# The first mixer's output product moved beside the second convolution, its normalisation given to ScalarE, and ScalarE's softmax parts of the attention layers issued some steps later

### Which function is being tuned?

```python
xn = _layernorm(x, axis=-1)
x = x + _L0_gnn_ref(xn, ...) + _L0_mix_ref(xn[None], Wqkv, Wout, bout)[0]   # convolutions; linear attention
x = x + _L0_ffn_ref(_layernorm(x, axis=-1)[None], gate_w, gate_b, ...)[0]   # top-1 gate, 8 experts
...
# _L0_mix_ref: out = q @ (k^T v) / n per head, then @ Wout^T + bout; q = x @ Wq^T
# gat_conv, twice in the second layer:
e = leaky_relu(es[src] + ed[dst]); m = segment_max(e, dst); p = exp(e - m[dst])
out = segment_sum(h[src] * (p / z[dst]), dst)
```

### What does the change do?

A new side, `MixProduct`, goes with the second convolution: per pass it copies one block of normalised rows to a staging tile, turns it (2 transposes), copies it (ACT), multiplies it by `k.mix` (2 matmuls) and writes the product over the block it came from (DVE). The middle stage loses those transposes and matmuls and adds the product for a whole group at a time; the 7 normalisations of a group move from DVE to ACT, behind the root. In the attention layers ACT's `exponentiate`, `keep` and `place` move from 9, 11 and 5 steps ahead of a chunk to 7, 6 and 3, and DVE's `loss` from its part 12 steps ahead to a part of its own 5 ahead.

```diff
+class MixProduct:
...
+    def sync(self, sp, s):
+        sp.sem_inc(s.turned, 1)
+        with self.nc.sync.Fori(0, NB) as i:
+            sp.wait_ge(s.turned, i + 1)
+            sp.dma_start(s.staged[:, :], s.xn[:, bass.ds(i, 1), :].rearrange("p a d -> p (a d)")).then_inc(s.stage_ready, 16)
...
+    def pe(self, pe, s, i, h):
+        first = isinstance(i, int)
+        if h == 0:
+            if not first:
+                pe.wait_ge(s.copied, i)
+            pe.wait_ge(s.stage_ready, 16 * i + 16)
+            for c in range(2):
+                last = self.nc.tensor.transpose(s.pt[:, c * P:(c + 1) * P], s.staged[:, c * P:(c + 1) * P], self.k.ident[:, :])
+            last.then_inc(s.turned, 1)
+            return
+        pe.wait_ge(s.copied, i + 1)
+        if not first:
+            pe.wait_ge(s.kept, i)
+        for c in range(2):
+            last = self.nc.tensor.matmul(s.po[:, 0:D], s.xt[:, c * P:(c + 1) * P], self.k.mix[:, c, :], start=(c == 0), stop=(c == 1))
+        last.then_inc(s.made, 1)
...
+    def act(self, act, s, i):
+        act.wait_ge(s.turned, i + 2)
+        act.wait_ge(s.made, i + 1)
+        self.nc.scalar.activation(s.xt[:, :], s.pt[:, 0:D], ACT.Copy).then_inc(s.copied, 1)
...
+    def scale(self, dve, s, i):
+        dve.wait_ge(s.made, i + 2)
+        self.nc.vector.tensor_copy(s.xn[:, bass.ds(i, 1), :], s.po[:, 0:D].unsqueeze(1)).then_inc(s.kept, 1)
...
@@ stage_mid
-                    for src, at in ((acc, 0), (rows, 2)) if kind == "row" else ((rows, 0),):
+                    for src, at in ((acc, 0),) if kind == "row" else ((rows, 0),):
...
-                    for at, rhs in ((0, w_sb), (2, k.mix)):
+                    for at, rhs in ((0, w_sb),):
...
+                    nc.vector.tensor_tensor(x, x, xn[:, g * CG:(g + 1) * CG, :], ALU.add).then_inc(v, c.one())
+                    dve.wait_ge(v, c.n)
                     for j in range(CG):
                         b = g * CG + j
                         dve.wait_ge(made, b + 1)
-                        nc.vector.tensor_tensor(x[:, j, :], po[:, b % PO, D:2 * D], x[:, j, :], ALU.add).then_inc(mixed, 1)
-                        dve.wait_ge(mixed, b + 1)
...
+                    if g:
+                        dve.wait_ge(normed, g * CG)
                     group_moments(nc, dve, v, c, stats, mean[:, :], var[:, :], t[:, :])
...
-                    for j in range(CG):
-                        b = g * CG + j
-                        nc.vector.tensor_scalar(xn[:, b, :], acc[:, b, 0:D], mean[:, j:j + 1], rstd[:, j:j + 1],
-                                                ALU.subtract, ALU.mult).then_inc(normed, 1)
+                    nc.vector.scalar_tensor_tensor(out=mean[:, :], in0=mean[:, :], scalar=-1.0, in1=rstd[:, :], op0=ALU.mult, op1=ALU.mult
+                                                   ).then_inc(normable, 1)
...
                         act.wait_ge(v, at_root[i])
                         nc.scalar.activation(dev[:, :], var[:, :], ACT.Sqrt).then_inc(rooted, 1)
+                        act.wait_ge(normable, i + 1)
+                        for j in range(CG):
+                            nc.scalar.activation(xn[:, i * CG + j, :], acc[:, i * CG + j, 0:D], ACT.Identity, scale=rstd[:, j:j + 1],
+                                                 bias=mean[:, j:j + 1]).then_inc(normed, 1)
@@ stage_gat, DVE
-                    if c:
-                        dve.wait_ge(kept_done, c)
-                        nc.vector.tensor_scalar(loss[:, c % 2, :], kept_share[:, :], -1.0, None, ALU.add).then_inc(loss_done, 1)
+
+                def take_loss(c):
+                    dve.wait_ge(kept_done, c)
+                    nc.vector.tensor_scalar(loss[:, c % 2, :], kept_share[:, :], -1.0, None, ALU.add).then_inc(loss_done, 1)
...
-                    for offset, part in ((-18, local_maxima), (-15, across_steps), (-12, shift_scores)):
+                    for offset, part in ((-18, local_maxima), (-15, across_steps), (-12, shift_scores), (-5, take_loss)):
@@ stage_gat, ACT
-                    for offset, part in ((-11, keep), (-9, exponentiate), (-5, place)):
+                    for offset, part in ((-7, exponentiate), (-6, keep), (-3, place)):
@@ gps_two_layers
-                stage_aggregate(nc, k, "conv1", table[1], acc, k.weight)
+                stage_aggregate(nc, k, "conv1", table[1], acc, k.weight, side=MixProduct(xn))
```

More of the change, by code:

```diff
@@ L433, in dve_end, with __init__, open, pe_start @@
                 v.tensor_scalar(self.k.dots[r, g, a * DH0:(a + 1) * DH0], s.dots[r, c:c + DH0], 1.0 / NODES, None, ALU.mult)
+class MixProduct:
+    def __init__(self, xn):
+        self.xn = xn
+    def open(self, nc, k, ctx):
+        self.nc, self.k = nc, k
+        sb, ps, sem = allocators(nc, ctx, "mixrow")
+        self.staged, self.xt = sb("staged", [P, D]), sb("xt", [P, D])
+        self.pt, self.po = ps("pt", [P, 512]), ps("po", [P, 512])
+        self.stage_ready, self.turned, self.copied, self.made, self.kept = (sem(n) for n in ("stage_ready", "turned", "copied", "made", "kept"))
+        return self
+    def sync(self, sp, s):
[3 more added lines that the diff above has]
+            sp.dma_start(s.staged[:, :], s.xn[:, bass.ds(i, 1), :].rearrange("p a d -> p (a d)")).then_inc(s.stage_ready, 16)
+    def pe_start(self, pe, s):
+        pe.sem_inc(s.made, 1)
+    def pe(self, pe, s, i, h):
[14 more added lines that the diff above has]
+        last.then_inc(s.made, 1)
+    def pe_end(self, pe, s):
+        pass
+    def act_start(self, act, s):
+        pass
+    def act(self, act, s, i):
+        act.wait_ge(s.turned, i + 2)
+        act.wait_ge(s.made, i + 1)
+        self.nc.scalar.activation(s.xt[:, :], s.pt[:, 0:D], ACT.Copy).then_inc(s.copied, 1)
+    def act_end(self, act, s):
+        pass
+    def dve_start(self, dve, s):
+        pass
+    def vary(self, dve, s, i):
+        pass
+    def scale(self, dve, s, i):
+        dve.wait_ge(s.made, i + 2)
+        self.nc.vector.tensor_copy(s.xn[:, bass.ds(i, 1), :], s.po[:, 0:D].unsqueeze(1)).then_inc(s.kept, 1)
+    def dve_end(self, dve, s):
+        pass
 RING = 4
@@ L983, in stage_mid @@
         xin = sb("xin", [P, 2, CG, D])
-        xt = sb("xt", [P, XT, 4 * P])
+        xt = sb("xt", [P, XT, 2 * P])
         xg = sb("xg", [P, XT, 2 * P])
@@ L1007, in stage_mid @@
         loaded, x_there, stored, numbered, sent = sem("loaded"), [sem("x_there0"), sem("x_there1")], sem("stored"), sem("numbered"), sem("sent")
-        turned, copied, made, finished, mixed = sem("turned"), sem("copied"), sem("made"), sem("finished"), sem("mixed")
+        turned, copied, made, finished, normable = sem("turned"), sem("copied"), sem("made"), sem("finished"), sem("normable")
         v, rooted, normed = sem("v"), sem("rooted"), sem("normed")
```

### Where does the old version spend its time?

The page is one execution under the profiler, slowest core; times in us unless marked ns, Lnnn a source line. Parts: engine busy times, 40 slices in busy tenths (PEclk is TensorE's granted clock), DMA queues, the critical chain, the costliest instruction groups (busy, mean ns, idle before and its releaser), DMA issues. The chain is left out here.

```text
span 6456.4 us, 81996 instructions
## 1 busy us (share of the span) xinstructions
PE 4490.9 (70%) x16388; PEld 3021.7 (47%) x16389; DVE 3890.2 (60%) x13154; ACT 2355.2 (36%) x8194; POOL 3615.6 (56%) x3642
## 2 busy tenths in 40 slices
PE   6577777555556686997377777775466666678898
PEld 4454555434444475665144444443244444434566
DVE  8655566555555664334577777776577778765110
ACT  3233333200000022222277777774355445533222
POOL 0477777477777722222667777745777777600232
PEclk7788888777777787998677777777677777788899
DMA  3333333333333332333744444423444444332221
GB/s 137 105 111 111 110 111 111 114 103 104 103 104 103 104 101 75 80 81 86 202 108 116 115 115 117 115 71 86 124 124 127 129 128 129 102 128 83 55 34 26
DMA packets 402467, 675.28 MB, mean 105 GB/s; under 512 B 87335, under 2 KB 285331, under 8 KB 400608
## 3 DMA queue, kind: packets, MB, share of 16 engines
q0 software_dynamic: 181552, 458.16, 27.1%
q1 hardware_dynamic: 204656, 205.41, 10.2%
q10 hardware_dynamic: 15936, 8.23, 0.6%
HBM read 557.34 MB, written 108.96 MB: 103 GB/s over the span
## 5 line engine op out<-in xcount | busy, mean ns | idle before, releaser
L1762 POOL DMA_INDIRECT gat_rows<-table,src_idx x1664 | 1653.5, 994 | 594.1 <-issue 448.6
L157 POOL DMA_INDIRECT conv_rows<-table,tile_src x1568 | 1501.3, 957 | 752.1 <-issue 468.5
L1825 PE MATMUL gat_bank<-gat_rows,gat_hot 128*128 128x264 f32 (+1 forms) x3328 | 1311.6, 532 | 559.6 <-DVE acc L1694 382.3
L191 PE MATMUL conv_part<-conv_rows,conv_hot 128*128 x3328 | 1096.6, 498 | 695.0 <-POOLq L150 609.8
L191 PEld LDWEIGHTS conv_part<-conv_rows,conv_hot 128*128 128x128 f32 x3328 | 825.7, 257 | 974.6 <-issue 815.4
L228 DVE TENSOR_TENSOR acc<-acc,conv_part 128x256 f32 x1664 | 701.2, 421 | 845.1 <-PE conv_part L191 720.4
L1825 PEld LDWEIGHTS gat_bank<-gat_rows,gat_hot 128*128 128x128 f32 x3328 | 749.1, 253 | 902.8 <-DVE acc L1694 584.1
L1869 ACT ACTIVATE gat_rows<-gat_rows 128x64 f32<-128x64 f32 (+1 forms) x4160 | 1164.2, 366 | 0.1
L1694 DVE TENSOR_TENSOR acc<-acc,gat_bank 128x264 f32 (+1 forms) x1664 | 702.9, 422 | 379.3 <-PE gat_bank L1825 220.8
L215 DVE TENSOR_SCALAR conv_hot<-iota,lane,weight 128x128 f32<-128x128 f32 x1664 | 448.6, 358 | 8.4 <-PEq L91 8.4
L1228 ACT ACTIVATE mid_xt<-mid_pt 128x512 f32<-128x512 f32 x49 | 29.1, 596 | 1089.3 <-PE mid_pt L1065 1089.2
(11 more groups left out here) (555 smaller groups left out, 6026.1 us busy)
## 6 DMA issues: line engine op xcount, KB each, us to landing
gat_rows<-table,src_idx POOLq DMA_INDIRECT x1664
conv_rows<-table,tile_src POOLq DMA_INDIRECT x1568, 2.8
experts_w<-in_L_ffn_w SPq DMA_DIRECT2D x16, 1024.0 KB, 10.8
table<-acc SPq DMA_DIRECT2D x14, 896.0 KB, 4.1
gat_rec<-record SPq DMA_DIRECT2D x52, 160.2 KB
experts_x<-slots SPq DMA_DIRECT2D x8, 1032.0 KB, 6.3
slots<-prep_zeros SPq DMA_DIRECT2D x8, 1024.0 KB, 17.1
experts_wd<-in_L_ffn_Wd SPq DMA_DIRECT2D x8, 1024.0 KB
```

What stands on the lines that cost most here:

```text
L157: nc.gpsimd.indirect_dma_start(out=rows[:, t % RINGT, :], out_offset=None, in_=table, in_offset=bass.IndirectOffsetOnAxis(ap=k.tile_src[:, ...
L191: nc.tensor.matmul(part[j % BANKS][:, 0:D], hot[:, h, j, :], rows[:, bass.ds(slots[j], 1), :].rearrange("p a d -> p (a d)"), start=True, s ...
L1762: nc.gpsimd.indirect_dma_start(out=rows[:, s % SLOTS, :], out_offset=None, in_=table, in_offset=bass.IndirectOffsetOnAxis(ap=k.src_idx[:, ...
L1825: nc.tensor.matmul(bank[s % BANKS][:, 0:ROW], hot[:, s // G % 2, s % G, :], rows[:, s % SLOTS, :], start=True, stop=True).then_inc(multipl ...
```

### How long did it take before?

| what | value |
|---|---|
| time, median of 3 (lowest to highest) | 6465.92 us (6450.89 to 6468.62) |
| the profiled execution's own time; its span | 6458.15 us; 6456.4 us |
| busy PE / DVE / ACT / POOL | 70% / 60% / 36% / 56% |
| GB/s in the slices of the first convolution (slices 3 to 7) | 111 110 111 111 (with a side), POOL 7 tenths |
| GB/s in the slices of the second convolution (slices 10 to 14) | 103 104 103 104 103 (without one), POOL 7 tenths |
| ACT busy in the two attention layers | 7 tenths in the first, 4 to 5 in the second |
| middle stage, about 2300 to 2490 us: PE / DVE / ACT busy of the 150 us from 2300 | 136.0 / 107.9 / 53.9 us |

### Did it help?

Faster: a run takes 1.5% less time than it did.

The changed kernel takes 6363.55 us (median of 4 runs, 6357.83 to 6367.27) against 6465.97 us (median of 4) for the kernel before on the same chip: a ratio of 0.9846, 95% interval 0.9828 to 0.9863. It is 102 us faster, where 52 were forecast; the median lies 1.5 us under the low end of the range.

A forecast was written before the change was run, and what follows sets the result against it. It took TensorE to bound the middle stage, then a ScalarE chain with VectorE's operations, and GpSimd's gathers the second convolution and attention layers: 6466 - 30 + 3 - 25 = 6414 us, between 6365 and 6460.

The forecast's parts named there:

- The step that failed: Attention layers: ScalarE's 648 and 134 us of waits are mostly slack; issuing its parts later gives back about 25 us.
- The forecast's yardstick: Attention layers: GpSimd's gathers bind, only 123 us lost waiting for a product to free rows, about 25 of it recoverable.
- a chain through ScalarE: Middle stage: rows, statistics, root, normalise, copies, gate become the bound with VectorE's small operations; a group takes 21 us, not 25.
- The forecast's term for TensorE: Middle stage: removed transposes and matmuls take 49 x 1.39 = 68 us off TensorE, some 55 of them real.
- The way to a slower kernel: Attention layers: TensorE waits for an exponential issued at that step, about 1 us in each of 104 chunks, giving 6540 us.
- the strongest rival: First attention layer: the clock falling after TensorE's pause makes it long; lifted, 1200 us or less; no chance given.

### Why was the prediction right in its direction and short in its size?

**The main cause of the measured outcome is one offset in the attention layers.** ScalarE's exponential of a chunk stood 3 steps behind the VectorE part whose result it takes (issued 12 steps ahead of the chunk, the exponential 9). Both engines work through their lists in program order, so ScalarE, which also scales the rows of every step, could never be more than 3 steps ahead of VectorE there, and VectorE then waited for products of rows that were not scaled yet. With that single offset moved from 9 to 7 the kernel before took 6400.56 us against 6448.06, ratio 0.9925: 48 us, where the whole change won 102. With all offsets of the change alone it won 70 us (ratio 0.9891). The middle stage gave most of the rest, 24.5 us in the trace. The other place where ScalarE takes a result of VectorE is `keep`, the small exponential of how far the running maximum grew, issued 4 steps behind its VectorE part. What orders the runs is the smaller of the two leads:

| kernel | lead at keep, at the exponential (steps) | VectorE's wait for products in the first layer, us | first attention layer, us |
|---|---|---|---|
| before | 4, 3 | 127.6 | 1240.1 |
| keep alone moved (and the loss that takes its result) | 9, 3 | 135.2 | 1243.9 |
| exponential and place moved | 4, 5 | 49.2 | 1189.7 |
| exponential alone moved | 4, 5 | 51.7 | 1182.1 |
| all offsets moved, nothing else | 9, 5 | 26.4 | 1167.6 |
| the change | 9, 5 | 31.0 | 1170.3 |

Smallest lead 3, 4 and 5 goes with about 1242, 1186 and 1169 us, and VectorE's wait for products falls with it. That the gain of the first step (50 to 58 us) exceeds the 39.9 us of the stop that it removes was measured, but how the rest divides among the engines was not taken apart. The step from 4 to 5 is less certain: there `keep`, and on VectorE the loss that takes its result, move together.

**The step that failed** is the size of the attention layers' gain: the forecast called ScalarE's 648 us of waits at `keep` and 134 at the exponential mostly slack and gave the two layers 25 us; they gave 74 in the trace (69.8 and 3.8). It was nearly right for the large wait: with the exponential moved and keep left, ScalarE still stood 227.4 us at keep in the first layer, and the layer was 58 us shorter; moving `keep` (with the loss) as well gave 14.5 more. It was wrong for the small one, 39.9 us in the first layer, since that came with ScalarE only two steps past its last stop and nothing in hand. The forecast's yardstick, GpSimd's 123.3 us of waiting for freed rows, was not what followed the gain. That wait fell by 73.6 us, as much as the two layers, but by coincidence: GpSimd's time between gathers rose by 23.9, and in the first layer the wait stood at 25.7 us with the exponential alone moved and at 28.8 with all offsets, where the layer took 1182.1 and 1167.6. That GpSimd's gathers bind this layer is therefore not shown.

**The second layer gained next to nothing**, 3.8 us, no more than traces of the same code differ. There GpSimd was close to its limit before: 826.4 us busy and 230.4 us between gathers out of 1122 us, with only 22.9 us of waiting for a product. The forecast did not part the two layers.

**The middle stage** was put at 30 us less, a group at 21 us instead of 25; measured were 24.5 us, 19.8 instead of 24.0. The size was near, the step on what bounds the stage was not: the forecast called TensorE the bound, being busy 23 of 25 us, and after it a chain through ScalarE together with VectorE's operations in order. With the product out and the normalisation still on VectorE, TensorE had 42 us less to do (116.3 against 158.4 us) and VectorE 6.6 us less, and the stage was only 8.2 us shorter. With the normalisation given to ScalarE as well, VectorE lost 15.0 us and the stage 16.3, though ScalarE's part grew. In both steps the stage follows VectorE's work in order and not TensorE's; the normalisation moved alone, with the product left in the stage, was not run. The forecast's term for TensorE was off too: it took two records of 397 ns for a block's product where the rows have four (196 for 49 blocks), and 55 us as really saved, where TensorE's busy time fell by 42. The clock fell as the forecast had allowed for, 0.83 to 0.73 over the stage; what that cost was not tried.

The Trainium skill, page "Perfetto Trace Analysis", section "Identifying the Most-Contended Engine", takes the engine with the highest occupancy as the one to optimise first, and judges TensorE by MFU (the share of its peak arithmetic) and by the busy share of its weight loads. In this stage of the kernel before, weight loads were busy 140.2 us and VectorE 135.1, so by the weight loads TensorE would come first, by a narrow margin; the stage followed VectorE, and the measurement decides. With the product out (99.2 and 128.5 us) the same comparison names VectorE, and the trace agrees.

**The second convolution** was charged 3 us and took 0.9 more. GpSimd's 784 gathers kept their pace (median 957 ns, 954 before) and TensorE, with the side's products, was busy 15.7 us more in a stage where it still waited 386.4 us for gathered rows. The side's products and its copies on VectorE, groups by line and shape of the kernel after (out<-in, shape, count, then busy us, mean ns, and idle before):

```profile
L473 PE MATMUL mixrow_po<-mix,mixrow_xt 128*128 128x256 f32 x196 | 50.3, 379 | 0.0
...
L498 DVE COPY xn<-mixrow_po 128x256 f32 x48 | 19.9, 414 | 0.0
```

**The way to a slower kernel** that the forecast named was TensorE waiting for an exponential issued at the step of its own turn of the probabilities. It exists and is small: TensorE's waits for the exponential rose from 18.0 to 34.7 us over both layers, not by 1 us in each of 104 chunks.

**The clock** of TensorE was the strongest rival once the result was known: in the first layer the granted clock (1.00 is full speed) went from 0.72 to 0.79 with the change. With 14 idle products per chunk put into TensorE's pauses and all offsets as before, it stood at 0.81 and the kernel took 6447.69 us against 6448.06. So a higher clock alone did not bring the gain, unless the 98.6 us that the idle products added to TensorE's busy time hid some of it; whether the gain would be as large if the clock had stayed at 0.72 was not tried.

The Trainium skill, page "TensorE: Matmul & The Clock Gate", section "HAM oscillation — how this bites in real kernels", reckons the loss from a half-rate clock as the time spent there times one half. As an estimate by that page: 0.72 means 56% of 1240 us at the lower level, 0.81 means 38% of 1235, and half the difference is about 112 us to win. The run won 5 us in that layer, no more than traces of the same code differ, so this trace does not agree with the rule.

### What carries over to other kernels?

Where in-order engines hand each other parts of a software pipeline, write down for each hand-over how many steps apart the two sides are issued: the smallest number sets how far one engine can run ahead, and the longest wait in the profile need not be there. Here a wait of 227 us with work in hand was nearly all slack, and one of 39.9 us right behind it, with nothing in hand, cost more than its own length. To find the engine that sets a stage's pace, compare what the stage loses with what each engine loses: TensorE, busy nine tenths of the time, lost 42 us and the stage 8.

### What was not expected of the hardware?

In the first attention layer of the kernel before, the granted clock alternates between its two levels within a chunk of some 22 us. In the two chunks from 3780 to 3827 us it is at 2.4 GHz until TensorE has paused 2.8 to 3.0 us for VectorE ahead of the fifth step, and at 1.2 GHz for 10 to 13 us from shortly after that pause. At the lower level VectorE's additions, and so the products of a step, came every 0.88 us, close to ScalarE's own pace of 0.98 us for four scalings (3.91 us for 16). That fits that lifting the clock alone changed so little: TensorE then waited longer for ScalarE's scaled rows, 135.8 us against 109.1.

Taking products and transposes of 73.7 us out of the middle stage (53.3 and half of 40.8 us, busy times of groups that overlap with others) took only 42 us off TensorE's busy time (158.4 to 116.3 us, with the normalisation on VectorE), while its clock there fell from 0.83 to 0.72.
